# Graph attention: two passes over the edges become one with a running maximum

**Profile.** One profiled execution on the slowest core, in us unless ns is written; L12 is line 12 of the kernel. 1 busy time (PEld: TensorE's weight loads), 2 busy tenths in 40 slices (PEclk: granted clock), 3 DMA queues, 4 the chain that ended last, 5 costly groups with the idle time before them and its releaser, 6 DMA issues. The chain is left out here.

```text
span 18207.9 us, 681121 instructions
## 1 busy us (share of the span) xinstructions
PE 13197.7 (72%) x247461; PEld 10231.2 (56%) x247462; DVE 11996.0 (66%) x68604; ACT 6299.6 (35%) x42794; POOL 6019.0 (33%) x6174
## 2 busy tenths in 40 slices
PE   5358866438965565655788888888888888888887
PEld 3132244325644454544577777777777777777776
DVE  7267777732245555455777777777777777777777
ACT  0018821101110010100455555555555555555555
POOL 4777777766657667577000000000000000000000
PEclk9559988759987777777555555555555555555555
DMA  0100023311133333333100000000000000000000
GB/s 22 23 10 2 2 76 98 77 54 30 33 96 105 97 97 105 88 105 105 15 4 4 4 4 4 4 4 4 4 4 4 4 4 4 4 4 4 4 4 18
DMA packets 378634, 606.04 MB, mean 33 GB/s; under 512 B 184109, under 2 KB 258574, under 8 KB 375212
## 3 DMA queue, kind: packets, MB, share of 16 engines
q0 software_dynamic: 249728, 468.82, 10.3%
q1 hardware_dynamic: 126124, 99.43, 1.8%
HBM read 505.48 MB, written 62.30 MB: 31 GB/s over the span
## 5 line engine op out<-in xcount | busy, mean ns | idle before, releaser
L2282 PE MATMUL lr_ZI<-ls_h,ls_V 128*128 128x1 f16 x150000 | 5008.7, 166 | 1674.9 <-DVE ls_h L2331 1416.9
L2282 PEld LDWEIGHTS lr_ZI<-ls_h,ls_V 128*128 128x128 f16 x150000 | 4489.9, 104 | 2682.0 <-DVE ls_h L2331 2646.2
L2299 ACT ACTIVATE ls_tg<-lr_ZI 128x2 f32<-128x2 f32 x12500 | 2154.7, 172 | 4614.4 <-PE lr_ZI L2282 4525.2
L2238 POOL COPY ls_HT<-ls_h 128x250 f32 x50 | 19.8, 395 | 9357.7 <-DVE ls_h L2336 9357.7
L2326 DVE TENSOR_TENSOR_SCAN lr_c<-ls_tg,ls_one_hc 128x2 f32<-128x2 f32 x12500 | 2123.1, 171 | 1425.0 <-ACT ls_tg L2299 1300.3
L2282 PE MATMUL lr_ZO<-ls_h,ls_V 128*128 128x1 f16 x75000 | 2864.6, 165 | 0.0
L669 PE MATMUL prop_sum<-prop_G,prop_S 128*128 128x256 f32 x4992 | 1825.7, 545 | 1378.0 <-DMA prop_G<-hop_table,prop_idx 1378.0
L655 POOL DMA_INDIRECT prop_G<-hop_table,prop_idx x2496 | 2368.0, 949 | 1057.7 <-issue 710.1
L2282 PEld LDWEIGHTS lr_ZO<-ls_h,ls_V 128*128 128x128 f16 x75000 | 2483.3, 104 | 0.0
L669 PEld LDWEIGHTS prop_sum<-prop_G,prop_S 128*128 128x128 f32 x4992 | 1400.5, 287 | 1803.3 <-issue 1490.9
L2331 DVE TENSOR_TENSOR ls_h<-ls_to 128x1 f16<-128x1 f32 x12500 | 2028.1, 163 | 479.7 <-ACT ls_to L2304 16.6
(11 more groups left out here) (425 smaller groups left out, 14749.8 us busy)
## 6 DMA issues: line engine op xcount, KB each, us to landing
prop_G<-hop_table,prop_idx POOLq DMA_INDIRECT x2496
mow_W<-in_L_ffn_W SPq DMA_DIRECT2D x16, 1024.0 KB, 10.8
moe_out<-me_Ys SPq DMA_DIRECT2D x108, 128.0 KB, 1.7
gm_AG<-gat_atable,gm_idx POOLq DMA_INDIRECT x832
all_X<-gat_table,gs_idx POOLq DMA_INDIRECT x832
hop_table<-ht_T SPq DMA_DIRECT2D x50, 256.0 KB, 2.1
sd_records<-sc_rec,sc_place POOLq DMA_INDIRECT x784
ss_records<-me_recs,me_places POOLq DMA_INDIRECT x540
```

Source lines behind the costliest of these rows:

```text
L2282: mm = nc.tensor.matmul(place(hf, bank, col, 1), (V2 if part == "21" else V1)[:, q, ROWS.index(row), :], hx[:, prev, q, 1:2], start=False, ...
L2299: nc.scalar.activation(tg[:, s % 2, m, :], place(hf, m, col, 2), ACT.Tanh, scale=back).then_inc(gates[m], 1)
```

**Old kernel.**

- time, median of three runs: 18218.88 us (18216.11 to 18219.23)
- time of the profiled execution: 18209.66 us
- its span: 18207.9 us
- busy PE, DVE, ACT, POOL: 13197.7, 11996.0, 6299.6, 6019.0 us
- gathers of gat_max begin: 1267.5 to 2344.6 us
- gathers of gat_sum begin: 2363.5 to 3491.1 us
- granted TensorE clock, 1500 to 2000 us and 3000 to 3300 us: 1.00 and 0.82

**Computes.**

```python
h_src = (x @ W_src).reshape(n, HEADS, OUT_DIM)
a_src = jnp.einsum('nhc,hc->nh', h_src, att_src)     # a_dst alike from W_dst
e = a_src[src] + a_dst[dst]
e = jnp.where(e > 0, e, NEG_SLOPE * e)
m = jax.ops.segment_max(e, dst, num_segments=n)
p = jnp.exp(e - m[dst])
denom = jax.ops.segment_sum(p, dst, num_segments=n)
alpha = p / jnp.maximum(denom[dst], 1e-16)
msg = alpha[:, :, None] * h_src[src]
out = jax.ops.segment_sum(msg, dst, num_segments=n).reshape(n, HC) + bias
```

**Patch.** gat_max, the table of `a_src` and the array that kept the gathered `a_src` are gone. The row of the table is 266 numbers long: `h_src`, `a_src`, and `a_src` in three bf16 parts. gat_attend makes one pass. It holds a running maximum per node: for each tile a bf16 product puts a large power of two where an edge belongs to a node, four more products add the edge's `a_src`, and VectorE reduces over the edges; equal blocks within a group are merged, and `acc` is scaled by the exponential of the difference when a group raises the maximum of its first block. Three groups are in work at once: group n is summed, n+1 gets its logits, n+2 its maxima. VectorE makes the messages of the first four tiles of a group, ScalarE those of the other four, head by head. GpSimd makes S between its gathers, tile by tile; ScalarE makes a bf16 copy of it. In gat_tables the transposes of a block are put ahead of the product of the one before.

```diff
+TERMS = 3
+TW = D + HEADS + TERMS * HEADS // 2
...
-def gat_max(nc, k, atable, SRT, tile_block, AE, QT):
...
-def gat_sum(nc, k, table, SRT, tile_block, AE, QT, acc, room):
...
+def gat_attend(nc, k, table, order, SRT, tile_block, QT, bigi, acc, room):
...
+        NM, NO, NT = 2, 2, 4
+        PARTS = ((0, 2), (2, 4))
+        LATE = PARTS[-1][1]
...
+            def _(act):
...
+                def halve(n, r):
+                    act.wait_ge(built, n + 1)
+                    nc.scalar.copy(Sb[:, r % 2], S[:, r]).then_inc(halved, 1)
+                def collect(n, r, i):
+                    act.wait_ge(got[r], before + i * (16 * U) + 16 * U)
+                    nc.scalar.copy(GA[:], GH[:, r]).then_inc(collected, 1)
+                def sources(n, r):
+                    act.wait_ge(aturned, n + 1)
+                    nc.scalar.copy(AT[:, r % 2], psA[0:TA, 0:P]).then_inc(acopied, 1)
...
+                def messages(n, r):
+                    act.wait_ge(weighed, n + 1)
+                    for u in range(LATE, U):
+                        for h in range(HEADS):
+                            last = nc.scalar.activation(M[:, r % 2, u, h, 0:HD], G[:, r, u, h * HD:(h + 1) * HD], ACT.Copy,
+                                                        scale=M[:, r % 2, u, h, HD:HW])
+                        last.then_inc(carried, 1)
+                def step(n, r, i, there):
+                    if there(0):
+                        act.wait_ge(carried, (U - LATE) * (n + 1))
                         act.wait_ge(msgs, NPART * (n + 1))
+                    if there(0) and there(4):
+                        index(n + 4, r)
+                    if there(0):
+                        correct(n)
+                    if there(3):
+                        collect(n + 3, (r + 3) % NS, i + 1 if r else i)
+                    if there(2):
                         take_turned(n + 2)
+                    if there(3):
+                        halve(n + 3, (r + 3) % NS)
+                    if there(1):
+                        weigh(n + 1, r + 1)
+                        messages(n + 1, (r + 1) % NS)
+                    if there(3):
+                        sources(n + 3, (r + 3) % NS)
...
             def _(pool):
+                def build(n, r):
+                    pool.sem_inc(turns)
+                    for u in range(U):
+                        last = nc.gpsimd.tensor_scalar(S[:, r, u], k.cols[:], local[:, r, u:u + 1], None, ALU.is_equal)
+                    last.then_inc(built, 1)
...
+                with pool.Fori(1, QUADS) as i:
                     for r in range(NS):
                         n = NS * i + r
                         pool.wait_ge(indexed, n + 1)
+                        build(n - 1, (r - 1) % NS)
+                        fetch(n, r)
...
             def _(pe):
+                def turn_sources(n):
+                    pe.wait_ge(collected, n + 1)
+                    nc.tensor.matmul(psA[0:TA, 0:P], GA[:].rearrange("p u q -> p (u q)"), eye[:], start=True, stop=True).then_inc(aturned, 1)
+                def spread_out(n, r, u):
+                    if u == 0:
+                        pe.wait_ge(halved, n + 1)
+                        pe.wait_ge(acopied, n + 1)
+                    pe.wait_ge(topped, n * U + u + 1)
+                    out = psM[u % NM]
+                    nc.tensor.matmul(out[:, 0:HEADS * P], Sb[:, r % 2, u], bigs[:].rearrange("p h e -> p (h e)"), start=True, stop=False,
+                                     skip_group_check=True)
+                    for h in range(HEADS):
+                        last = nc.tensor.matmul(out[:, h * P:(h + 1) * P], pick[:, u, h], AT[:, r % 2], start=False, stop=(h == HEADS - 1),
+                                                skip_group_check=True)
+                    last.then_inc(spread, 1)
...
+                    for u in range(U):
+                        if there(2):
+                            spread_out(n + 2, (r + 2) % NS, u)
+                        if u == 1 and there(1):
+                            ask(n + 1, blocks)
+                        if u == 2 and there(2):
+                            turn(n + 2, (r + 2) % NS)
+                        if u == 5 and there(3):
+                            turn_sources(n + 3)
+                        if there(0) and u >= 1:
+                            product(n, r, u - 1)
+                    if there(0):
+                        product(n, r, U - 1)
...
             def _(dve):
...
+                def largest(n, r, u):
+                    dve.wait_ge(spread, n * U + u + 1)
+                    nc.vector.tensor_reduce(top[:, r % 2, u + 1], psM[u % NM][:, 0:HEADS * P].rearrange("p (h e) -> p h e", h=HEADS),
+                                            AXX, ALU.max).then_inc(topped, 1)
...
+                    reduce = [lambda u=u: largest(n + 2, r, u) for u in range(U)] if there(2) else nothing
+                    into = [lambda u=u: add(n, u, b[u]) for u in range(U)] if there(0) else nothing
+                    bases()
+                    if there(0):
+                        dve.wait_ge(weighed, n + 1)
+                        message(r, 0)
...
+                    reduce[0]()
+                    reduce[1]()
+                    if there(0):
+                        scale(n, b[0])
+                    into[0]()
+                    whole()
+                    reduce[2]()
+                    into[1]()
+                    plus()
+                    reduce[3]()
+                    into[2]()
+                    leaky()
+                    reduce[4]()
+                    into[3]()
+                    minus()
+                    reduce[5]()
+                    into[4]()
+                    guard()
+                    reduce[6]()
+                    into[5]()
+                    equal()
+                    reduce[7]()
+                    own()
+                    into[6]()
+                    most()
+                    into[7]()
+                    high()
+                    low()
+                    middle()
+                    lowest()
```

More of the change, by code:

```diff
@@ L714, in gat_tables @@
         A = ph.sb("A", [P, NB, 2 * HEADS])
-        mins = ph.sb("mins", [P, HEADS])
-        shift = ph.sb("shift", [P, HEADS])
-        As = ph.sb("As", [P, NB, HEADS])
+        ends = ph.sb("ends", [P, 2, HEADS])
+        size = ph.sb("size", [P, 1])
+        top = ph.sb("top", [P, 1])
+        ex = ph.sb("ex", [P, 1], I32)
+        tail = ph.sb("tail", [P, NB, TW - D])
+        halves = tail[:].bitcast(BF16)[:, :, 2 * HEADS:2 * (TW - D)]
+        left = ph.sb("left", [P, NB, HEADS])
+        big = bigi[:].bitcast(F32)
         psT = [ph.ps(f"T{j}") for j in range(2)]
@@ L776, in _ @@
-                ch(nc.vector.tensor_scalar_mul(As[:], A[:, :, 0:HEADS], -1.0))
-                nc.vector.tensor_reduce(mins[:], As[:].rearrange("p b h -> p h b"), AXX, ALU.max).then_inc(reduced, 1)
+                normalise(0, 0, True)
+                normalise(1, 1, True)
+                for j in range(2):
+                    normalise(2 + j, j)
+                    take(0, j, True)
+                with dve.Fori(1, NB // 2 - 1) as i:
+                    for j in range(2):
+                        normalise(2 * i + 2 + j, j)
+                        take(i, j)
@@ new lines, in _ @@
+                for j in range(2):
+                    take(NB // 2 - 1, j)
+                dve.wait_ge(taken, 2 * NB)
+                heads = A[:, :, 0:HEADS].rearrange("p b h -> p h b")
+                ch.mark(nc.vector.tensor_reduce(ends[:, 0], heads, AXX, ALU.max))
+                ch.mark(nc.vector.tensor_reduce(ends[:, 1], heads, AXX, ALU.min))
+                ch.mark(nc.vector.tensor_copy(tail[:, :, 0:HEADS], A[:, :, 0:HEADS]))
+                ch.mark(nc.vector.tensor_copy(halves[:, :, 0:HEADS], A[:, :, 0:HEADS]))
@@ new lines, in _ @@
+                ch.mark(nc.vector.tensor_copy(QT[:, :, 0:HEADS], A[:, :, HEADS:2 * HEADS]))
+                ch.wait()
+                ch.mark(nc.vector.scalar_tensor_tensor(ends[:, 0], ends[:, 1], -1.0, ends[:, 0], ALU.mult, ALU.max))
+                ch(nc.vector.tensor_tensor(left[:], A[:, :, 0:HEADS], halves[:, :, 0:HEADS], ALU.subtract))
+                ch(nc.vector.reduce_max(size[:], ends[:, 0], AXX))
+                nc.vector.tensor_scalar_max(size[:], size[:], 2.0 ** -60).then_inc(reduced, 1)
@@ L791, in _, with turn @@
                 pe.wait_ge(folded, 1)
-                def block_of(i, j, first=False):
-                    n = 2 * i + j
+                def turn(n, j, first=False):
                     pe.wait_ge(normed, n + 1)
@@ L800, in block_of, with product @@
                     last.then_inc(trans, 1)
+                def product(n, j, first=False):
                     pe.wait_ge(copied, n + 1)
@@ L806, in block_of @@
                     last.then_inc(prod_s, 1)
[L808 to L812, removed]
+                turn(0, 0, True)
+                turn(1, 1, True)
```

(217 more changed lines are left out.)

307 lines of the change are left out of this document (62 added, 245 removed).

**Forecast.** GpSimd no longer binds; a loop across engines takes 17 us per group, 1768 us, plus 35 to fill and drain: 1803 us, 435 less than 2238. Predicted 17785 us, between 17610 and 17990.

**Effect.** The kernel now needs 3.6% less time.

The changed kernel takes 17564.14 us (median of 8 runs, 17554.12 to 17571.76) against 18219.05 us in the same comparison: a ratio of 0.964 with a 95% interval of 0.963 to 0.9651, 655 us less. That is faster than the range of the prediction allowed (17610 to 17990 us).

What follows compares the result with a forecast made beforehand.

Steps and rivals of the forecast that it cites:

- That mechanism: Edge passes: both bound by GpSimd's gathers, 21.5 us per group together; the change removes one of the two sets of gathers.
- the sign: Whole kernel: faster by over 0.2% with a chance of 0.91, within 0.2% 0.02, slower 0.07.
- The step that failed: Single pass, time of one group of eight tiles: 17 us per group, 1768 us before fill and drain.
- a loop across engines: Single pass: VectorE's first reduction to guarded logits, ScalarE's messages, copies and next spread, waiting sums; 17 us per group.
- 5 us of ScalarE's messages: Loop of the single pass: ScalarE's sixteen messages at under 386 ns each, about 5 us per group.
- 2 us in which the sums wait: Loop of the single pass: the sums wait behind the logit products on TensorE, about 2 us per group.
- 35 to fill and drain: Ends of the single pass: 35 us to fill and drain, on top of 1768 us.
- 2238 before: Old kernel's maximum and sum passes: 1092 us and 1146 us, together 2238 us.
- 14.7 us busy per group: VectorE in the single pass: 10.7 us of large operations and 4 us for some twenty small ones at 0.2 us each.
- the 13.5 us: GpSimd's group in the single pass: 11.0 us of gathers and 2.3 us or a little more of 0/1 matrices; no longer binds.
- The 1.4 us per matrix: Strongest way to the other side: GpSimd slow at elementwise work, group 22.2 us, pass 2345 us, time 18325 us.
- there the prediction was right: Table stage: covered by GpSimd's scatter, so nothing was counted for its change.

**Why the prediction was wrong in size.**

- **What happened.** The kernel became 655 us faster because two passes over the edges, in each of which GpSimd issued 832 gathers at 1.25 us or more with almost no other wait, became one. The stretch from the first gather to the last addition went from 2246 to 1594 us. That mechanism was forecast, and so was the sign.
- **The step that failed is the length of a group of eight tiles.** The prediction put 17 us on it, a loop across engines: 8 us of VectorE from the first reduction to the guarded logits, 5 us of ScalarE's messages, 2 us of copies and the next spread, and 2 us in which the sums wait. It measured 14.88 us. The difference, 2.1 us in each of 104 groups, is 220 us; the forecast time and the measured one are 221 us apart, and what is left (46 us instead of 35 to fill and drain, 2246 us instead of 2238 before, 3 us outside the pass) cancels. The cause of the 14.88 us is that GpSimd's gathers and matrices take 14.9 us per group without a wait, and that VectorE's work with its gaps is as long. One group of the changed kernel in time order (start, duration in us):

```profile
2002.89 1.27 DVE L1120 TENSOR_REDUCE gs_top<-gs_M 128x4 f32<-128x512 f32 x2
2010.22 0.17 DVE L1204 TENSOR_SCALAR gs_e<-gs_e 128x32 f32<-128x32 f32 x1
2010.42 0.26 ACT L958 ACTIVATE gs_M<-gs_e 128x32 f32<-128x32 f32 x1 [0.86 <-DVE gs_e L1204]
2010.71 3.92 ACT L968 ACTIVATE gs_M<-all_X,gs_M 128x64 f32<-128x64 f32 x16
2014.55 0.24 ACT L949 CAST gs_AT<-gs_A 96x128 bf16<-96x128 f32 x1
2015.25 0.39 PE L1040 MATMUL gs_M<-gs_AT,gs_pick 96*128 96x128 bf16 x4
2016.35 1.28 DVE L1120 TENSOR_REDUCE gs_top<-gs_M 128x4 f32<-128x512 f32 x2
```

  Over 65 groups in the middle of the pass the means are 8.3 us from the first reduction to the guarded logits, 4.3 us for the exponential and the messages, and 2.4 us from there to the next first reduction, together the time of a group. So the terms of 8, 5 and 2 us were near, and the 2 us of waits should not have been added: VectorE's waits for the products that it adds (1.16 us per group) lie inside the first stretch. With GpSimd making one matrix of eight, so that it holds up nothing, the same three means are 8.3, 4.3 and 2.4 us.
- **The loop is not tight where it closes.** The spread of a group's first tile was done 1.2 us before VectorE began to reduce it (mean of the same 65 groups): between the guarded logits and that reduction VectorE is busy with work of its own for 5.7 of 6.7 us, beside ScalarE's messages. So messages, copies and spread together took about 5.5 us of that time, where 7 were forecast. With ScalarE copying the next group's source terms ahead of its messages instead of behind them (and GpSimd relieved, so that it could not hide the effect), the time of a group fell only from 14.85 to 14.37 us.
- **VectorE's work was overpriced.** 14.7 us busy per group were forecast; 12.6 were measured. The durations were right: the busy times of its groups of operations by line add up to 1552 us, 14.9 us per group. But operations that wait for nothing overlap at their ends, and the forecast laid them end to end. In time order (start, duration in us):

```profile
2014.71 0.19 DVE L1154 TENSOR_TENSOR gs_F<-gs_left,gs_F 128x32 bf16<-128x32 f32 x1
2014.84 0.16 DVE L1166 TENSOR_TENSOR gs_pair<-gs_mine,gat_QT 128x4 f32<-128x4 f32 x1
2014.92 0.16 DVE L1167 TENSOR_TENSOR gs_pair<-gs_fin,gat_QT 128x4 f32<-128x4 f32 x1
2015.00 0.69 DVE L1209 TENSOR_TENSOR gs_M<-all_X,gs_M 128x512 f32<-128x512 f32 x1
2015.60 0.16 DVE L1170 SCALAR_TENSOR_TENSOR gs_pair<-gs_pair 128x8 f32<-128x8 f32 x1
```

  Three small operations of 0.16 to 0.19 us begin 0.08 to 0.13 us apart, and the message of 0.69 us is followed after 0.60 us. The Trainium skill says in "VectorE: DVE Perf Modes", section "The DRAIN you can't avoid", that the next operation does not start until the one in front has left the pipeline, but that a next one "that is not held starts earlier"; the trace shows the second.
- **ScalarE's messages were priced near enough.** Sixteen were put at 5 us; they take 3.92 (the line of ScalarE above with x16). Each shows 334 ns, yet that makes 245 ns apiece, again by overlap. The Trainium skill gives for this in "ScalarE: Activation LUTs", section "What ACT_TABLE_LOAD costs", 186 ns plus 0.833 ns per element, 93 ns for a scale read from memory, and an overlap of 93 ns; an estimate from that page for 64 elements is 332 ns and 239 ns apiece, and the trace agrees.
- **GpSimd was underpriced, and came to bind as well.** A 128x128 matrix was put at 292 ns, the time of another operation of that size; it measured 591 ns (median). The gathers of a group, put at 11.0 us, took 10.0, the matrices 4.9 us: 14.9 us and not the 13.5 us at which the prediction said that GpSimd no longer binds. The 1.4 us per matrix at which the change would have lost did not come. The Trainium skill sends elementwise work to VectorE in "GPSIMD Engine Reference", section "4.1 Engine selection"; it puts GpSimd at about half VectorE's speed with two tensor inputs and near line rate with one. The matrices have one, and the last part is not borne out here: one operation of VectorE that compares and multiplies 128x128 takes 342 ns (median of 2520 in a later layer), and the eight matrices of a group take it 1.22 us in one operation, about a quarter of GpSimd's time.
- **Two limits of the same length stop it at 14.9 us.** With GpSimd's matrices cut to one of eight a group still took 14.85 us, and GpSimd idled for 4.0 us of it. With VectorE's reductions halved it took 14.83 us, and GpSimd waited for nothing but its own issue. With both it fell to 13.58 us. VectorE's side of it is 12.6 us of work and 2.3 us of gaps, of which 1.16 us are waits for the first products of a group and 0.69 us the reading of block numbers.
- **TensorE's clock may have a part in these waits; that stays open.** In the changed kernel TensorE was granted 0.50, the lower of its two clocks (1.2 GHz), from 2016.0 to 2019.0 us, after it had stood idle for 2.89 us until ScalarE's copy; from 2012.0 to 2015.5 and from 2019.5 to 2024.5 us it was granted 1.00. Four products of the spread took 0.63 us at the lower clock and 0.39 us at the higher, and VectorE's wait for products ended behind that stretch:

```profile
2015.03 0.39 PE L1037 MATMUL gs_M<-gs_bigs,gs_Sb 128*128 128x512 bf16 x1 [2.89 <-ACT gs_AT L949]
2017.85 0.63 PE L1040 MATMUL gs_M<-gs_AT,gs_pick 96*128 96x128 bf16 x4 [0.22 <-DVE gs_top L1120]
2019.97 0.39 PE L1040 MATMUL gs_M<-gs_AT,gs_pick 96*128 96x128 bf16 x4
2020.07 0.42 DVE L1220 TENSOR_TENSOR gat_acc<-gat_acc,gs_O 128x260 f32 x1 [0.71 <-PE gs_O L1068]
```

  Over 1500 to 2500 us the mean was 0.80. No run holds the clock up, so what it costs is not shown.
- **The parts of the change.** One pass with one gather of each tile makes the gain. ScalarE's half of the messages is worth 125 us: with all of them on VectorE the kernel took 17689.39 us. The matrices on GpSimd are worth nothing: with all of them on VectorE it took 17552.21 us, 12 us less. The reordered table stage began its last store of a block at 531.5 us instead of 652.0, yet the gathers of the pass began only 5 us earlier, since GpSimd's scatter, which ran until 1245 us, covers the stage; there the prediction was right.

**What to carry to other kernels.**

When two passes that share a bound become one, price each engine's group in the merged pass by its stream in program order, with the overlap of operations that do not wait for each other. Where a loop across engines is added up, count a wait once: here it lay inside a stretch that was already priced. Where two engines come out equal, relieving one shows nothing: relieve both before calling either harmless. And the place of an operation can decide its price: with GpSimd relieved, 1.22 us more on VectorE cost 0.01 us per group where it stood in a wait; as much work that was moved from ScalarE to the head of VectorE's group cost 1.24 us.

**What was not expected of the hardware.**

- GpSimd's comparison of 128 columns with one number per partition takes 591 ns, twice the 292 ns of its selection by position on the same size. The shortest of all 832 took 590 ns. The eight of the first group took 4.67 us from 1257.29 us on, and VectorE was idle from 1248.84 to 1259.52 us; so it is not VectorE's work beside it that makes them slow.
- An indirect gather of 128 rows costs GpSimd 0.946 us (median) and 0.30 us to the next one with rows of 1064 bytes, as with 1024 before; with rows of 16 bytes its median was 0.944 us. The longer row cost GpSimd nothing, but the median time from issue to landing rose from 1.7 to 2.8 us between rows of 1024 and of 1064 bytes.
